# Numbering the first sixteen expert blocks from three batches' counts, and running the last two shared steps at the end

### Which function is being tuned?

```python
x = x + xattn(layernorm(x), ctx)                       # 16 heads, 77 keys a batch
def ffn(x):                                            # x is the layernorm of the line above
    scores = softmax(xf @ gate_w.T)                    # 8 experts
    _, idx = top_k(scores + gate_b, 2)
    w = take_along_axis(scores, idx)
    h  = silu((xf @ w1[e] + b1[e]) * (xf @ w3[e] + b3[e]))     # 176 hidden
    oe = h @ w2[e] + b2[e]
    y  = sum of w * oe over the two chosen experts
    z  = the same expression with the shared expert's weights
    return y + z
x = x + ffn(layernorm(x))
```

### What was edited?

- The steps are ordered as 6 shared, 20 pair, 2 shared.
- The block table is made in two parts. The first 16 blocks (8 pairs) are full blocks: they are numbered from the counts of the first three batches and hold only rows of these. The other 24 are numbered after the last batch, less those taken. The first part counts in iteration 2 and gives rows in iteration 3.
- SyncE loads the first 7 pairs when the sends of three batches have landed (the last batch's sends have a semaphore of their own), then writes the padding rows (`fill`), loads pair 7, and waits for the last sends before pair 8.
- GpSimd sends batch 2 before it makes the second copy of batch 3. The ranking of batch 2 and its weights each move one iteration earlier. The last batch's attention output is turned and projected in `ps_t` instead of `ps_x`.
- TensorE's register loads (`pick`) stand at the end of the iteration before, instead of ahead of the up-projection.
- VectorE waits for the last step ahead of the final sums.

```diff
-SEQ = [("shared", s) for s in range(NSH)] + [("pair", s) for s in range(NSB)]
+NEARLY = 16
+NES = NEARLY // 2
+FRONT = 6
+SEQ = [("shared", s) for s in range(FRONT)] + [("pair", s) for s in range(NSB)] + [("shared", s) for s in range(FRONT, NSH)]
...
@@ SyncE
-            for e in range(E):
-                sp.dma_start(xs[bass.ds(rows[e], P), :], fill[e * P:(e + 1) * P, :]).then_inc(fill_in, 16)
-            sp.wait_ge(dead_in, 16)
-            sp.wait_ge(fill_in, 16 * E)
-            sp.wait_ge(sent, 16 * 2 * NI)
-
-            for s in range(NSB):
+            def load_pair(s):
                 k = s % RING
                 if s >= RING:
                     sp.wait_ge(z_done[k], 32 * (s // RING))
...
+            sp.wait_ge(tab_ready, 1)
+            sp.wait_ge(sent, 16 * 2 * NT * (B - 1))
+            for s in range(RING):
+                load_pair(s)
+
+            sp.wait_ge(frow_ready, 1)
...
+            for e in range(E):
+                sp.dma_start(xs[bass.ds(rows[e], P), :], fill[e * P:(e + 1) * P, :]).then_inc(fill_in, 16)
+            for s in range(RING, NES):
+                load_pair(s)
+            sp.wait_ge(tab_ready, 2)
+            sp.wait_ge(dead_in, 16)
+            sp.wait_ge(fill_in, 16 * E)
+            sp.wait_ge(sent_last, 16 * 2 * NT)
+            for s in range(NES, NSB):
+                load_pair(s)
...
@@ GpSimd
-            second_copy(3)
             send(2, range(NT))
+            second_copy(3)
             send(3, range(NT))
             for s in range(NSB):
                 scatter(s)
...
@@ VectorE
+            def block_counts(k):
+                counts = ps_x[one, (2 * NT + k) * E:(2 * NT + k + 1) * E]
+                first, op = (1, ALU.is_ge) if k == 0 else (0, ALU.is_gt)
+                dve.wait_ge(cnt_ready, k + 1)
...
+            def block_rows(k):
+                n0, n = (0, NEARLY) if k == 0 else (NEARLY, NBLK - NEARLY)
...
             for j in range(NSTEP + 2):
                 if j == 0:
                     router_softmax(B - 2)
-                if j == 3:
+                if j == 2:
                     slots(B - 2)
                     places(B - 2)
+                if j == 3:
+                    block_rows(0)
+                    note_taken()
                 if j == 4:
                     router_scores(B - 1)
                 if j == 6:
-                    tables()
+                    block_counts(1)
+                if j == 7:
+                    block_rows(1)
...
-                if j == 3:
+                if j == 2:
                     weights(B - 2)
+                    block_counts(0)
...
+            dve.wait_ge(y_moved, NSTEP)
             for b in range(B):
                 final(b)
...
@@ TensorE
+            def pick(j):
+                kind, s = SEQ[j]
+                if kind == "shared":
+                    picked[j] = (E, E)
+                    return
+                pe.wait_ge(tab_ready, 1 if s < NES else 2)
+                _, picked[j] = nc.values_load_multi_w_load_instructions(
+                    tab[0:1, 2 * s:2 * s + 2], [PE_ENGINE], min_val=0, max_val=E,
...
             def up(j):
-                kind, s = SEQ[j]
                 if j == 0:
                     pe.wait_ge(up_folded, N_FOLD)
                     pe.wait_ge(w2_in, 48)
-                if kind == "pair":
...
             turn_block(0)
+            pick(0)
             for j in range(NSTEP + 2):
                 if j + 1 < NSTEP:
                     turn_block(j + 1)
...
                 if j >= 2:
                     down(j - 2)
                 if j == 3:
                     router(B - 1)
-                if j == 5:
-                    count_tokens()
+                if j + 1 < NSTEP:
+                    pick(j + 1)
```

More of the change, by code:

```diff
@@ L58 @@
 C_J = C_EB + E
-C_LE = C_J + 16
+C_LE = C_J + 17
 C_BI = C_LE + E * E
@@ L123, in build @@
         idx_a, idx_b = sb("idx_a", NI, i32), sb("idx_b", NI, i32)
-        t_gt, t_nb, t_cum, t_c = sb("t_gt", E * 16), sb("t_nb", E), sb("t_cum", E * E), sb("t_c", E)
-        t_le, t_nbm = sb("t_le", NBLK * E), sb("t_nbm", NBLK * E)
-        t_eb, t_x, t_off = sb("t_eb", NBLK), sb("t_x", NBLK), sb("t_off", NBLK)
+        t_gt, t_full, t_left, t_cum, t_c = sb("t_gt", E * 16), sb("t_full", E), sb("t_left", E), sb("t_cum", E * E), sb("t_c", E)
+        t_over, t_taken, t_skip, t_first = sb("t_over", E + 1), sb("t_taken", E + 1), sb("t_skip", E), sb("t_first", 2)
+        t_le, t_jump = sb("t_le", NBLK * E), sb("t_jump", NBLK * E)
+        t_eb, t_x = sb("t_eb", NBLK), sb("t_x", NBLK)
         tab = sb("tab", 2 * NBLK + E, i32)
@@ L206, in build @@
         ties_ready, eqb_ready = sem("ties_ready"), sem("eqb_ready")
-        sent = sem("sent")
-        cnt_ready, tchain, tab_ready = sem("cnt_ready"), sem("tchain"), sem("tab_ready")
+        sent, sent_last = sem("sent"), sem("sent_last")
+        cnt_ready, cnt_read, tchain, tab_ready, t_zero = (sem(n) for n in ("cnt_ready", "cnt_read", "tchain", "tab_ready", "t_zero"))
+        frow_ready, over_ready, taken_ready = sem("frow_ready"), sem("over_ready"), sem("taken_ready")
         blk_in = [sem(f"blk_in{k}") for k in range(RING)]
@@ L279, in _ @@
                 sp.dma_start(w2_up[k][HS:P, :], w2m[HS:P, bass.ds(second * D, D)]).then_inc(blk_in[k], 16)
+            sp.wait_ge(tab_ready, 1)
[3 more added lines that the diff above has]
+            sp.wait_ge(frow_ready, 1)
+            _, rows = nc.values_load_multi_w_load_instructions(
+                tab[0:1, 2 * NBLK:2 * NBLK + E], [SP_ENGINE], min_val=0, max_val=DEAD - P,
+                skip_runtime_bounds_check_because="an expert's first row plus its count of at most 2048 tokens")
+            for e in range(E):
[8 more added lines that the diff above has]
+                load_pair(s)
             for k in range(RING):
@@ L369, in send @@
                     i = b * NT + t
+                    done = sent_last if b == B - 1 else sent
                     pool.indirect_dma_start(xs, bass.IndirectOffsetOnAxis(ap=idx_a[:, i:i + 1].bitcast(u32), axis=0),
-                                            xpa[:, i * ROW:(i + 1) * ROW], None).then_inc(sent, 16)
+                                            xpa[:, i * ROW:(i + 1) * ROW], None).then_inc(done, 16)
                     pool.indirect_dma_start(xs, bass.IndirectOffsetOnAxis(ap=idx_b[:, i:i + 1].bitcast(u32), axis=0),
-                                            xpb[:, i * ROW:(i + 1) * ROW], None).then_inc(sent, 16)
+                                            xpb[:, i * ROW:(i + 1) * ROW], None).then_inc(done, 16)
             def scatter(s):
@@ L383, in _ @@
             pool.memset(mhalf[:, :], -0.5).then_inc(pads, 1)
+            pool.memset(t_taken[:, :], 0.0).then_inc(t_zero, 1)
+            pool.memset(t_first[:, :], 0.0).then_inc(t_zero, 1)
+            pool.memset(t_over[:, 0:1], 0.0).then_inc(t_zero, 1)
             pool.memset(ones_b[:, :], 1.0).then_inc(rank_consts, 1)
@@ L436, in _ @@
             split_scores(2)
+            send(2, range(NT))
             second_copy(3)
-            send(2, range(NT))
             send(3, range(NT))
@@ L479, in move_aot @@
                 act.wait_ge(aot_ps_ready, b + 1)
-                act.activation(aot[:, :], ps_x[:, :], ACT.Identity, bias=bv).then_inc(aot_ready, 1)
+                act.activation(aot[:, :], t_bank(0) if b == B - 1 else ps_x[:, :], ACT.Identity, bias=bv).then_inc(aot_ready, 1)
             def normalise2(b):
@@ L626, in residual @@
                 dve.wait_ge(acc_ready, b + 1)
-                dve.tensor_tensor(acc[:, rows], ps_x[:, :], acc[:, rows], ALU.add).then_inc(x1_ready, 1)
+                dve.tensor_tensor(acc[:, rows], t_bank(1) if b == B - 1 else ps_x[:, :], acc[:, rows], ALU.add).then_inc(x1_ready, 1)
             def ln2(b):
@@ L731, in weights @@
                 dve.tensor_reduce(xpa3[:, tiles, P + 1], tok(gm[:, :]), AX, ALU.add).then_inc(w_ready, 1)
[L733 to L761, removed]
@@ new lines, in _, with tlink @@
+            one = slice(0, 1)
+            TLINKS = 11
+            def tlink(k, n, ins):
+                ins.then_inc(tchain, 1)
+                dve.wait_ge(tchain, k * TLINKS + n)
+            def block_counts(k):
+                counts = ps_x[one, (2 * NT + k) * E:(2 * NT + k + 1) * E]
+                first, op = (1, ALU.is_ge) if k == 0 else (0, ALU.is_gt)
+                dve.wait_ge(cnt_ready, k + 1)
+                if k == 0:
+                    dve.wait_ge(t_zero, 3)
+                else:
+                    dve.tensor_tensor(tab[one, 2 * NBLK:2 * NBLK + E], counts, cst[one, C_EB:C_EB + E], ALU.add).then_inc(frow_ready, 1)
+                    dve.wait_ge(taken_ready, 2)
+                dve.tensor_tensor(t_gt[one, :].rearrange("p (e j) -> p e j", e=E), counts.unsqueeze(2).broadcast_to([1, E, 16]),
+                                  cst[one, C_J + first:C_J + first + 16].unsqueeze(1).broadcast_to([1, E, 16]), op).then_inc(cnt_read, 1)
```

(52 more changed lines are left out.)

### What does the profiler show before the change?

One profiled execution on the slowest core, in us unless ns is written; L12 is line 12 of the kernel. 1 busy time (PEld: TensorE's weight loads), 2 busy tenths in 40 slices (PEclk: granted clock), 3 DMA queues, 4 the chain that ended last, 5 costly groups with the idle time before them and its releaser, 6 DMA issues.

```text
span 254.7 us, 4176 instructions
## 1 busy us (share of the span) xinstructions
PE 181.5 (71%) x1307; PEld 143.3 (56%) x1307; DVE 145.2 (57%) x354; ACT 108.5 (43%) x215; POOL 118.9 (47%) x140
## 2 busy tenths in 40 slices
PE   1629998878997998697695700888878879987100
PEld 0418886868885997585473500566655656665100
DVE  4599789696999789435748810244334443444035
ACT  0516648547655554715562200355534554453000
POOL 2599804018823782376237670002654556556600
PEclk9975999999998999799998665799999999999655
DMA  6300110593300110010001142321233332311176
GB/s 173 120 4 12 8 7 7 169 421 131 108 26 17 34 53 4 0 53 32 0 13 53 43 117 60 71 63 48 61 95 85 90 96 74 84 61 52 52 241 253
DMA packets 20393, 19.68 MB, mean 77 GB/s; under 512 B 8212, under 2 KB 17300, under 8 KB 20101
## 3 DMA queue, kind: packets, MB, share of 16 engines
q1 hardware_dynamic: 17681, 14.62, 19.4%
q0 software_dynamic: 2304, 4.79, 5.2%
q10 hardware_dynamic: 387, 0.01, 0.1%
HBM read 13.42 MB, written 6.91 MB: 80 GB/s over the span
## 4 chain that ended last, share of the span: by engine, by line
PE 38%; DVE 18%; issue 13%; DMA 11%; POOL 10%; ACT 6%; SPq 3%; POOLq 1%; DVEq 0%; ACTq 0%
PE ps_lg L1071 10%; PE ps_m L972 6%; PE ps_t L953 5%; DVE lg L611 4%; DVE mx L607 4%; DMA w_up<-w2m 3%; POOL xs L370 3%; DMA zs<-vw,x_all 3%; POOL xs L372 3%; PE ps_t L1096 3%; PE ps_lg L1049 2%; DMA vw<-zs 2%; POOL zs L379 2%; PE ps_lg L940 2%; PE ps_m L1081 2%
## 5 line engine op out<-in xcount | busy, mean ns | idle before, releaser
L379 POOL DMA_INDIRECT zs<-vw,x_all x40 | 38.3, 956 | 49.4 <-DVE vw L787 42.7
L1071 PE MATMUL ps_lg<-w_up_sb,xbt 128*128 (+1 forms) x112 | 42.2, 502 | 7.6 <-issue 5.3
L765 DVE TENSOR_TENSOR lg<-ps_lg,lg 128x352 f32<-128x352 f32 x28 | 14.7, 524 | 48.9 <-ACT lg L507 48.9
L972 PEld LDWEIGHTS ps_m<-vw,pt 128*128 128x128 f32 x320 | 38.3, 195 | 2.4 <-ACT pt L476 1.4
L972 PE MATMUL ps_m<-vw,pt 128*128 128x99 f32 (+1 forms) x320 | 39.0, 278 | 0.7 <-ACT pt L476 0.7
L953 PE MATMUL ps_t<-cst,lg 128*128 128x128 f32 x160 | 27.2, 310 | 7.8 <-ACT lg L468 4.6
L468 ACT ACTIVATE lg<-lg 128x1232 f32<-128x1232 f32 x16 | 19.7, 1231 | 29.4 <-DVE lg L611 29.4
L1071 PEld LDWEIGHTS ps_lg<-w_up_sb,xbt 128*128 128x128 f32 x112 | 20.1, 200 | 18.8 <-issue 13.2
L476 ACT ACTIVATE pt<-ps_t 128x512 f32<-128x512 f32 (+1 forms) x48 | 23.4, 518 | 14.6 <-PE ps_t L953 14.4
L507 ACT ACTIVATE lg<-ps_lg 128x352 f32<-128x352 f32 x28 | 13.0, 463 | 37.1 <-PE ps_lg L1071 37.1
L953 PEld LDWEIGHTS ps_t<-cst,lg 128*128 128x128 f32 x160 | 20.6, 161 | 11.6 <-ACT lg L468 6.5
(11 more groups left out here) (156 smaller groups left out, 336.1 us busy)
## 6 DMA issues: line engine op xcount, KB each, us to landing
x_all<-xs SPq DMA_DIRECT2D x40, 66.0 KB, 1.9
vw<-zs SPq DMA_DIRECT2D x4, 512.0 KB, 5.4
w_up_sb<-w_up SPq DMA_DIRECT2D x1, 1584.0 KB, 6.8
up_last_sb<-up_last SPq DMA_DIRECT2D x1, 1584.0 KB, 10.1
out<-acc SPq DMA_DIRECT2D x4, 256.0 KB, 2.6
x_all<-x SPq DMA_DIRECT2D x1, 768.0 KB, 6.1
w_up<-w2m SPq DMA_DIRECT2D x20, 32.0 KB, 2.1
zs<-vw,x_all POOLq DMA_INDIRECT x40, 2.2
```

The source lines that it names most:

```text
L379: pool.indirect_dma_start(zs, bass.IndirectOffsetOnAxis(ap=xblk[k][:, i * ROW + P:i * ROW + P + 1].bitcast(u32), axis=0), yo[k][:, i * D:( ...
L765: dve.tensor_tensor(two(p_sb[j % 2]), uv_banks(j, HID, UV), two(u_sb[j % 2]), ALU.mult).then_inc(p_ready, 1)
L972: last = pe.matmul(ps_m[:, o + w0:o + w1], tile_of(pt[i % 2], c), vw[:, v0 + w0:v0 + w1], start=(c == 0), stop=(c == NZC - 1))
L1071: last = pe.matmul(dst, tile_of(xbt[j % 2], i), w_up_sb[:, cols], start=True, stop=True)
```

### How long did it take before?

| | before |
|---|---|
| median of 3 runs | 258.27 us (256.5 to 258.32) |
| the profiled execution | 256.52 us, span 254.7 us |
| TensorE matmul busy | 181.5 us (71%) |
| VectorE busy | 145.2 us (57%) |
| GpSimd busy | 118.9 us (47%) |
| ScalarE busy | 108.5 us (43%) |
| granted TensorE clock, mean | 0.892 |

### What was predicted before the run?

Where the change acts, the kernel was taken to wait for dispatch, GpSimd's queue of sends. The terms summed as 14 - 4 - 4 + 1.5 = 7.5 us gained, about 250.5 us, range 245 to 255.

### Faster or slower?

The kernel now needs 6.4% less time.

The changed kernel takes 241.08 us (240.84 to 243.0, 4 runs) where the kernel before takes 258.05 us on the same chip: a ratio of 0.936, with a 95% interval of 0.931 to 0.942, or 17 us. The forecast was 250.5 us, in a range of 245 to 255. The direction was right, and the forecast gain of 7.5 us was less than half of the measured one. Some executions of any of these kernels are slower than the rest; the ratios leave these out, while the medians are over all runs.

What follows compares the result with a forecast made beforehand.

Steps and rivals of the forecast that it cites:

- The start of pair 0: Front of the pair steps: batch 2's sends land at 140.6 us, pair 0 turned at about 145, 14 us earlier.
- The stall at pair 7: GpSimd's scatters stand behind the last batch's later sends; pair 7 waits, turned near 173.5 us, a stall of 4 us.
- The register loads: TensorE's pair steps: loading registers earlier may give back 1 or 2 us in all, since the ring of 7 binds too.
- The tail: End of the kernel: two shared steps there slow the last pair's way through the pipeline by about 4 us.
- The shared steps at the end: Two steps, about 7 us, leave the front; at the end they are mostly hidden behind scatter and read back.

### Why the direction was right and the size was not

The main cause of the 17 us is the early start of the pair steps. The steps of the layer's network are 20 pair steps, which need tokens that were sent, and 8 shared steps, which do not. With all eight shared steps in front, and everything else of the change kept, making the first load wait for the last batch's sends again took 257.1 us where the early load took 239.6 us on the same chip: 17.5 us. Of these 14.0 us are the later start of pair 0 in the traces, and 3.0 us a longer way from there to pair 7, whose load then stood behind the writes of the padding rows. Against the kernel before, the change has pair 0 turned (transposed on TensorE, the first act of its step) at 144.0 instead of 159.3 us. The second cause is the place of the register loads: put back ahead of the up-projection they cost the changed kernel 5.0 us (244.7 against 239.7 us by the medians; 5.8 us by their ratios to the kernel before), and moved alone in the kernel before they gained 4.8 us. The two do not add up to 17, because a late start in the new order costs more than it did in the old one: the new order with the late first load took 257.1 us, where the kernel before with the cheaper register loads took 250.7 us on the same chip.

The forecast's sum, term by term, against the traces of before and after:

| part of the span | forecast, us | measured, us |
|---|---|---|
| pair 0 turned earlier | -14 | -15.3 |
| pair 0 to pair 7 | +4 | +2.7 |
| pair 7 to pair 19 (register loads) | -1.5, in all | -4.1 |
| pair 19 to the end | +4 | +0.8 |
| sum | -7.5 | -16.0 |

All four terms missed the same way, by 1.3, 1.3, 2.6 and 3.2 us; the last two, the register loads and the tail, are most of it. (From the 258.3 us that it started from, its sum gives 250.8 us; it said about 250.5.)

- *The start of pair 0: right.* The forecast took the sends of batch 2 as what gates it, had them begin at 127.7 us (measured 127.9), land at 140.6 (139.3), and pair 0 turned at 145 (144.0). TensorE was to stand idle some 8 us before it; the trace has 8.14 us.
- *The stall at pair 7: right in kind, and the sum of this part partly by luck.* The forecast saw that the last batch's ranking stands behind the turn of pair 0, its sends behind the ranking, and the scatters that free the ring behind the sends. It had the sends from 153 to 163 us; they ran from 152.6 to 162.4. Pair 7 was to be turned near 173.5 us and was turned at 171.2, after a wait of 2.66 us. But the 2.7 us that this part grew by are not that wait alone. The first three steps took 13.4 us, 2.4 more than before: the last batch's ranking and the second table now stand in them, and the turns of pair 2 and pair 3 waited for VectorE, 1.60 and 0.75 us. The next three were 1.8 us shorter, by the register loads. And with the register loads put back pair 7 hardly waited, while the part still took 27.0 us: a 4 us stall on top of steps of 3.36 us, as forecast, was not there.
- *The register loads: the first term that was mis-sized.* The forecast gave them 1 or 2 us in all, since the ring of 7 buffers binds too. They gave 5.0 us, and 4.1 us of it between pair 7 and 19. The ring's hold was overrated for a reason that the trace of before could have told: the way round the ring, from the turn of a pair to the turn of the pair seven later that uses the same buffer, runs through some three steps of TensorE before the scatter. Faster steps shorten that way too. From pair 7 to pair 14, which waited for its load in both traces, it was 25.4 us before and 21.4 us after. Over the 12 steps from pair 7 to 19 the shorter step is worth 12 x 0.60 = 7.2 us; 4.1 us of it was kept against the run with the register loads put back, and 3.1 us came back, nearly all as longer waits for loads (4.3 us in these steps against 1.6).
- *The tail: the second term that was mis-sized, by 3.2 us in the traces.* The forecast had the two shared steps at the end slow the last pair by 4 us. Before the change the last pair's first scatter started 12.6 us after the pair's turn (238.66 from 226.04), and after the change 12.5 us (221.80 from 209.28). VectorE finished the pair's rows 11.0 us after the turn before and 12.25 us after the change, so the two more steps slowed them by 1.3 us. Its last writes of `vw`, before:

```profile
236.60 0.42 DVE L787 SCALAR_TENSOR_TENSOR vw<-ps_t,x_all 128x256 f32<-128x256 f32 x1 [1.42 <-PE ps_t L1098]
```

  and after:

```profile
221.11 0.42 DVE L824 SCALAR_TENSOR_TENSOR vw<-ps_t,x_all 128x256 f32<-128x256 f32 x1
```

  In the old tail GpSimd was still working off its queue of scatters, with nothing but the issue gap between them, and the last pair's rows lay ready for 1.6 us:

```profile
236.14 0.96 POOL L379 DMA_INDIRECT zs<-vw,x_all  x1 [0.30 <-issue]
237.40 0.96 POOL L379 DMA_INDIRECT zs<-vw,x_all  x1 [0.31 <-issue]
238.66 0.96 POOL L379 DMA_INDIRECT zs<-vw,x_all  x1 [0.30 <-issue]
```

  In the new tail the last pair's scatter waits for its own rows (the idle time before is put down to VectorE):

```profile
221.80 0.96 POOL L395 DMA_INDIRECT zs<-vw,x_all  x1 [0.36 <-DVE vw L824]
```

  So what the two more steps cost the last pair had before been time in GpSimd's queue. The 0.8 us that the tail did grow by is about what the read back's wait for data grew by, from 6.12 to 7.06 us.
- *The shared steps at the end were given no gain of their own, and have none that the runs show.* With all eight in front again the kernel took 239.6 us, a ratio to before of 0.938 (0.927 to 0.949) against 0.936 and 0.934 for the changed kernel. They make pair 0 independent of two shared steps (144.0 against 147.7 us), but then TensorE idles 8 us and the last batch's ranking waits with it, and from pair 0 to pair 7 it takes 27.2 us instead of 21.6.

TensorE's clock shows as slow matmuls behind the idle stretch, about alike in both kernels. In the idle stretch before pair 0, from 136 to 145 us, the granted clock is 0.67 on average (of its two levels the lower, 1.2 GHz, is 0.5 and the upper, 2.4 GHz, is 1.0), and the up-projection right after it took 2.55 us where the next step's took 1.35:

```profile
144.45 2.55 PE L1117 MATMUL ps_lg<-w_up_sb,xbt 128*128 128x352 f32 x4
...
149.66 1.35 PE L1117 MATMUL ps_lg<-w_up_sb,xbt 128*128 x4
```

Before the change the same up-projection took 2.54 us, after 13.66 us of idle time. The Trainium skill, TensorE: Matmul & The Clock Gate, section "What's actually happening", has the array's clock halved after the engine was little busy; both traces agree in direction, with 0.67 here and 0.50 from 150 to 160 us before.

What the runs leave open: how much of the early start is owed to each of its parts (the ranking one iteration earlier, the sends ahead of the second copy), why the last batch's sends begin 2.8 us later (145.9 against 143.1 us) with the late first load than in the kernel before, and whether VectorE's second set of table operations costs anything in the changed kernel. None of these was tried alone.

### What carries over to other kernels?

Find the event that gates a stage, and ask whether its first pieces need all of it: here 16 of 40 blocks needed only three of four batches, and not waiting for the fourth was worth 17.5 us. The register loads between two groups of matmuls cost this kernel 0.60 us at every step; put such loads behind a longer run of queued matmuls and measure. Do not write such a gain off because a ring binds as well: first see how much of the way round the ring is made of the very steps that get shorter. And follow the last item by name to the end of the chain before you charge the tail with anything.
